# A gated cross-attention and FFN kernel: values of a quad moved one quad nearer to its scores

### What is the reference?

```python
def reference(...):
    def _L0_xattn_ref(pcd_up, pcd_down, Wq, Wk, Wv, Wskip):
        q = jnp.einsum('oc,bcn->bon', Wq, pcd_up)
        k = jnp.einsum('oc,bcm->bom', Wk, pcd_down)
        v = jnp.einsum('oc,bcm->bom', Wv, pcd_down)
        energy = jnp.einsum('bcn,bcm->bnm', q, k) / scale
        attention = jax.nn.softmax(energy, axis=-1)
        x = jnp.einsum('bnm,bcm->bcn', attention, v)
        skip = jnp.einsum('oc,bcn->bon', Wskip, pcd_up)
        return skip + x
    def _L0_ffn_ref(x, kernel, scale):
        w = kernel.astype(x.dtype) * 2.0 - 1.0
        return scale * jnp.einsum('bsi,if->bsf', x, w)
    x = x + jnp.tanh(g_xattn[0]) * _L0_xattn_ref(_layernorm(x, axis=-1), ctx_1024, ...)
    x = x + jnp.tanh(g_ffn[0]) * _L0_ffn_ref(_layernorm(x, axis=-1), L0_ffn_kernel, L0_ffn_scale)
    return x
```

### What does the change do?

It moves the skip product and the values of a quad from two quads behind its scores to one, and the FFN from three quads behind to two. The probabilities of the quad before are turned between the scores instead of behind them. The early (un-looped) quads and the tail are reordered to fit on all engines, and the first statistics of x are taken for two pairs at once from the third pair on.

```diff
--- before.py
+++ after.py
@@ -38,7 +38,6 @@
     KEY_GROUPS = CTX_PARTS
     VALUE_GROUPS = [(0, 2), (2, 4), (4, 6), (6, 8)]
     ALONE = 8
-    LATE_TURNS = (LAST - 2, LAST)
     POOL_PAIRS = (2, 3, 4, 5)
 
     with ExitStack() as stack:
@@ -89,7 +88,7 @@
         first_var_eps = sbuf("first_var_eps", [P, ALONE])
         first_rstd = sbuf("first_rstd", [P, ALONE])
 
-        ROUNDS = QUADS + 2
+        ROUNDS = QUADS + 1
         mean_var = sbuf("mean_var", [P, ROUNDS, 4, 2])
         var_eps = sbuf("var_eps", [P, ROUNDS, 4])
         minus_mean = sbuf("minus_mean", [P, ROUNDS, 4])
@@ -117,7 +116,7 @@
         gates_spread = ps_turned[:, 0:3]
         late_turned = {LAST - 1: ps_turned[:, :].rearrange("p (k m) -> p k m", k=NT),
                        LAST: ps_attn[0][:, :].rearrange("p (k m) -> p k m", k=NT)}
-        late_ffn = {9: scores_flat[0][0], 11: scores_flat[0][1], 12: scores_flat[1][0], 13: scores_flat[1][1]}
+        late_ffn = {10: scores_flat[0][0], 11: scores_flat[0][1], 12: scores_flat[1][0], 13: scores_flat[1][1]}
         last_halves = [(slice(0, N // 2), scores_flat[0][0]), (slice(N // 2, N), scores_flat[0][1])]
 
         def ffn_bank(u):
@@ -125,10 +124,7 @@
 
         def turned_bank(t, b):
 
-
-            if b == 0:
-                return ps_turned
-            return ps_ffn if t < 4 else ps_attn[1] if t not in LATE_TURNS else scores_flat[1][1]
...
@@ -265,31 +267,30 @@
             load_x_quad(1)
             load_ctx(1)
             load_ctx(2)
-            load_residual(1)
+            load_residual(0)
             load_x_quad(2)
+            sp.dma_start(signs_raw[:, :, :], signs.rearrange("(k p) f -> p k f", p=P)).then_inc(signs_loaded, 16)
             load_x_quad(3)
-            sp.wait_ge(x_loaded[3], 32)
-            sp.dma_start(signs_raw[:, :, :], signs.rearrange("(k p) f -> p k f", p=P)).then_inc(signs_loaded, 16)
             load_residual(2)
-            load_residual(0)
             load_x_quad(5)
             load_x_quad(4)
+            load_residual(1)
             for v in range(QUADS - 2):
+                if v + 6 < QUADS:
+                    load_x_quad(v + 6)
                 turn_hi(2 * v)
                 turn_hi(2 * v + 1)
                 turn_lo(2 * v)
                 turn_lo(2 * v + 1)
+                if v >= 1:
+                    store(v - 1)
                 if v + 3 < QUADS:
                     load_residual(v + 3)
-                if v + 6 < QUADS:
-                    load_x_quad(v + 6)
-                if v >= 1:
-                    store(v - 1)
+            store(QUADS - 3)
             turn_hi(LAST - 3)
+            turn_hi(LAST - 2)
             turn_lo(LAST - 3)
-            turn_hi(LAST - 2)
             turn_lo(LAST - 2)
-            store(QUADS - 3)
             store(QUADS - 2)
             store_last(sp, 0)
...
@@ -378,9 +379,7 @@
                 else:
                     pe.wait_ge(x1_ready, 2 * q)
 
-                if q >= 2:
-                    pe.wait_ge(probs_t_ready[1], 2 * q + (2 if 2 * q + 1 not in LATE_TURNS else 1))
-                if 2 <= q <= 5:
+                if 2 <= q <= 6:
                     pe.wait_ge(out_ready, 2 * q - 2)
                 for p in range(2):
                     for r, rows in enumerate(halves):
@@ -392,13 +391,10 @@
 
                 if t == 0:
                     pe.wait_ge(vals_ready, 2)
-                elif b and t in LATE_TURNS:
-                    pe.wait_ge(exp_ready, 2 * PAIRS)
-                    pe.wait_ge(probs_t_ready[1], t - 1)
-                elif t >= 4 and b and t % 2 == 0:
-                    pe.wait_ge(x1_ready, t)
                 else:
                     pe.wait_ge(probs_t_ready[b], t)
+                    if b and t % 2 == 0 and 4 <= t < LAST - 1:
+                        pe.wait_ge(out_ready, t - 3)
                 held = turned_bank(t, b)
                 for j in range(NT):
                     mm = pe.transpose(held[:, j * P:(j + 1) * P], probs[:, t % 4, b, j, :], ident[:, :])
@@ -431,13 +427,10 @@
 
                     if u == 0:
                         pe.wait_ge(signs_ready, 1)
-                        pe.wait_ge(probs_t_ready[1], 4)
-                    elif u in late_ffn:
+                    if u in late_ffn:
                         pe.wait_ge(exp_ready, 2 * LAST if u < 12 else 2 * PAIRS)
-                        if u == LAST - 2:
-                            pe.wait_ge(probs_t_ready[1], PAIRS)
                     elif u % 2 == 0:
-                        pe.wait_ge(out_ready, u - 1 if u < LAST - 1 else 11)
+                        pe.wait_ge(probs_t_ready[1], min(u + 4, PAIRS))
                     else:
                         pe.wait_ge(x1_ready, u + 2)
                 ffn_part(u, part, ffn_bank(u))
...
@@ -468,82 +461,69 @@
             make_keys(2)
             scores(2)
             make_values(2)
+            turn_probs(0, 0)
             scores(3)
             make_values(3)
-            turn_probs(0, 0)
             turn_probs(0, 1)
             turn_probs(1, 0)
+            skip(0)
...
+            turn_probs(4, 1)
+            scores(7)
+            turn_probs(5, 0)
             turn_probs(5, 1)
-
-            for q in range(4, QUADS - 1):
-                v, f = q - 2, q - 3
+            skip(2)
+            values(4)
+            values(5)
+            ffn(2, 0)
+            ffn(2, 1)
+            ffn(3, 0)
+            ffn(3, 1)
+
+            for q in range(4, QUADS):
+                v, f = q - 1, q - 2
+                turn_probs(2 * v, 0)
                 scores(2 * q)
+                turn_probs(2 * v, 1)
                 scores(2 * q + 1)
+                turn_probs(2 * v + 1, 0)
+                turn_probs(2 * v + 1, 1)
                 skip(v)
                 values(2 * v)
                 values(2 * v + 1)
-                turn_probs(2 * q - 2, 0)
                 ffn(2 * f, 0)
                 ffn(2 * f + 1, 0)
-                turn_probs(2 * q - 2, 1)
-                turn_probs(2 * q - 1, 0)
                 ffn(2 * f, 1)
                 ffn(2 * f + 1, 1)
-                turn_probs(2 * q - 1, 1)
-
-            scores(LAST - 1)
-            scores(LAST)
-            skip(QUADS - 3)
-            values(LAST - 5)
-            values(LAST - 4)
-            ffn(LAST - 7, 0)
-            turn_probs(LAST - 3, 0)
-            turn_probs(LAST - 3, 1)
-            ffn(LAST - 6, 0)
-            ffn(LAST - 7, 1)
-            ffn(LAST - 6, 1)
-            turn_probs(LAST - 2, 0)
-            turn_probs(LAST - 2, 1)
-            skip(QUADS - 2)
-            values(LAST - 3)
-            values(LAST - 2)
+
             turn_probs(LAST - 1, 0)
-            ffn(LAST - 5, 0)
+            skip(QUADS - 1)
             turn_probs(LAST - 1, 1)
             turn_probs(LAST, 0)
             turn_probs(LAST, 1)
-            skip(QUADS - 1)
-            ffn(LAST - 5, 1)
             values(LAST - 1)
-            ffn(LAST - 4, 0)
-            ffn(LAST - 4, 1)
             values(LAST)
+            ffn(LAST - 2, 0)
             ffn(LAST - 3, 0)
             ffn(LAST - 3, 1)
             turn_x1(LAST - 1)
-            ffn(LAST - 2, 0)
             ffn(LAST - 2, 1)
             turn_x1(LAST)
             ffn(LAST - 1, 0)
...
-            for q in range(4, QUADS - 1):
+            head(4)
+            head(5)
+            for q in range(4, QUADS):
+                v = q - 1
+                copy_probs(2 * v, 0)
+                copy_probs(2 * v, 1)
                 exponentials(2 * q, 0)
+                copy_probs(2 * v + 1, 0)
+                copy_probs(2 * v + 1, 1)
                 exponentials(2 * q, 1)
-                copy_probs(2 * q - 2, 0)
                 exponentials(2 * q + 1, 0)
-                copy_probs(2 * q - 2, 1)
                 exponentials(2 * q + 1, 1)
-                head(2 * q - 4)
-                copy_probs(2 * q - 1, 1)
-                copy_probs(2 * q - 1, 0)
-                head(2 * q - 3)
-            exponentials(LAST - 1, 0)
-            exponentials(LAST - 1, 1)
-            exponentials(LAST, 0)
-            copy_probs(LAST - 3, 0)
-            copy_probs(LAST - 3, 1)
-            exponentials(LAST, 1)
-            head(LAST - 5)
-            copy_probs(LAST - 2, 0)
-            head(LAST - 4)
-            copy_probs(LAST - 2, 1)
+                head(2 * v)
+                head(2 * v + 1)
             copy_probs(LAST - 1, 0)
             copy_probs(LAST - 1, 1)
+            copy_probs(LAST, 0)
             copy_probs(LAST, 1)
-            copy_probs(LAST, 0)
-            head(LAST - 3)
-            head(LAST - 2)
             late_head(LAST - 1)
             late_head(LAST)
             store_last(act, 1)
...
 
             for q in range(4, QUADS):
-                v, f = q - 2, q - 3
+                v, f = q - 1, q - 2
+                maxima(2 * q, 0)
                 result(2 * f - 1)
-                for b in range(2):
-                    maxima(2 * q, b)
-                for b in range(2):
```

(203 more changed lines are left out.)

88 lines of the change are left out of this document (42 added, 46 removed).

### What does the profiler show before the change?

The page is one execution under the profiler, slowest core; times in us unless marked ns, Lnnn a source line. Parts: engine busy times, 40 slices in busy tenths (PEclk is TensorE's granted clock), DMA queues, the critical chain, the costliest instruction groups (busy, mean ns, idle before and its releaser), DMA issues.

```text
span 106.3 us, 2377 instructions
## 1 busy us (share of the span) xinstructions
PE 98.4 (93%) x740; PEld 58.5 (55%) x740; DVE 85.4 (80%) x205; ACT 75.1 (71%) x312; POOL 78.3 (74%) x91
## 2 busy tenths in 40 slices
PE   6999999899968999899999999999999999996970
PEld 6877759755427368346744682568165273333550
DVE  1486999998999899999998998959895291879660
ACT  0433999899989999799898999798998437202200
POOL 2220499998799999999998899789978998822000
PEclk9999999999999999999999999999999999999997
DMA  3799997999102449695996664498578744765355
GB/s 79 198 232 283 330 240 209 275 230 213 35 0 49 90 89 303 120 98 151 290 285 115 182 233 88 96 215 230 57 101 231 234 78 115 198 89 143 146 193 160
DMA packets 25219, 17.82 MB, mean 168 GB/s; under 512 B 16374, under 2 KB 19190, under 8 KB 25206
## 3 DMA queue, kind: packets, MB, share of 16 engines
q1 hardware_dynamic: 24598, 17.32, 67.6%
q10 hardware_dynamic: 608, 0.34, 1.1%
HBM read 9.80 MB, written 4.19 MB: 132 GB/s over the span
## 4 chain that ended last, share of the span: by engine, by line
PE 39%; DMA 17%; DVE 15%; POOL 12%; SPq 9%; issue 4%; POOLq 0%; DVEq 0%
PE ps_attn L412 8%; DMA up<-in_x 7%; DMA x_all<-in_x 7%; PE ps_scores L368 7%; PE ps_ffn L424 6%; PE ps_attn L424 5%; POOL flat_lo L967 4%; PE ps_attn L387 4%; POOL probs L949 4%; DMA turned_hi<-flat_hi 3%; PE ps_scores L424 3%; DVE x_moments L720 3%; PE ps_turned L404 3%; POOL x_normed L959 3%; DVE x L772 3%
## 5 line engine op out<-in xcount | busy, mean ns | idle before, releaser
L561 ACT ACTIVATE probs<-ps_scores,minus_max 128x128 f32<-128x128 f32 x128 | 45.3, 390 | 2.5 <-DVE minus_max L762 2.0
L949 POOL TENSOR_TENSOR probs<-probs,inv_sums 128x512 f32<-128x512 f32 x32 | 33.0, 1044 | 2.6 <-DVE inv_sums L767 2.6
L561 ACT ACTIVATION_READ_ACCUMULATOR probs<-ps_scores,minus_max 128x1 f32 x128 | 29.4, 230 | 0.0
L762 DVE TENSOR_REDUCE minus_max<-ps_scores 128x4 f32<-128x512 f32 x32 | 20.4, 672 | 0.2 <-PE ps_scores L368 0.2
L967 POOL TENSOR_TENSOR flat_lo<-x_normed,flat_hi 128x512 f16<-128x512 f32 x14 | 16.2, 1173 | 0.0
L412 PE MATMUL ps_attn<-probs_t,vals 128*64 128x512 f32 x64 | 15.9, 608 | 0.0
L368 PE MATMUL ps_scores<-keys,up 64*128 64x128 f32 x224 | 15.2, 281 | 0.6 <-DVE up L757 0.6
L772 DVE TENSOR_TENSOR x<-ps_attn,x_all 128x512 f32<-128x512 f32 x16 | 11.0, 687 | 5.2 <-PE ps_attn L412 4.8
L368 PEld LDWEIGHTS ps_scores<-keys,up 64*128 64x128 f32 x224 | 13.3, 187 | 3.0 <-DVE up L757 1.4
L716 DVE BATCH_NORM_STATS2 x_moments<-up 128x6 f32<-128x512 f32 x16 | 10.8, 683 | 3.5 <-DMA up<-in_x 3.5
L571 ACT ACTIVATE probs_t<-ps_turned 128x512 f32<-128x512 f32 x16 | 9.6, 601 | 4.4 <-PE ps_turned L404 4.3
(11 more groups left out here) (91 smaller groups left out, 143.0 us busy)
## 6 DMA issues: line engine op xcount, KB each, us to landing
up<-in_x SPq DMA_DIRECT2D x16, 256.0 KB, 5.7
x_all<-in_x SPq DMA_DIRECT2D x7, 512.0 KB, 4.4
out<-x_all SPq DMA_DIRECT2D x6, 512.0 KB, 4.0
ctx_in<-in_ctx SPq DMA_DIRECT2D x1, 512.0 KB, 6.0
x_all<-in_x SPq DMA_DIRECT2D x2, 256.0 KB, 6.4
out<-x_all SPq DMA_DIRECT2D x2, 256.0 KB, 5.2
ctx_in<-in_ctx SPq DMA_DIRECT2D x1, 384.0 KB, 4.9
signs_raw<-in_L_ffn_kernel SPq DMA_DIRECT2D x1, 256.0 KB, 3.7
```

The source lines that it names most:

```text
L561: last = nc.scalar.activation(probs[:, t % 4, b, j, :], ps_scores[t % 2][b][:, j, :], ACT.Exp, bias=minus_max[:, t, b, j:j + 1], accum_out ...
L762: nc.vector.tensor_reduce(minus_max[:, t, b, :], ps_scores[t % 2][b][:, :, :], AX_X, ALU.max, negate=True).then_inc(max_ready, 1)
L949: nc.gpsimd.tensor_tensor(probs[:, t % 4, b, :, :], probs[:, t % 4, b, :, :], inv_sums[:, t, b, :, None].broadcast_to([P, NT, M]), ALU.mul ...
```

### How long did it take before?

| what | us |
|---|---|
| time, median of 3 (107.84 to 108.49) | 108.4 |
| the profiled execution's own time | 108.12 |
| its span | 106.3 |
| TensorE (PE) busy | 98.4 |
| VectorE (DVE) busy | 85.4 |
| GpSimd (POOL) busy | 78.3 |
| ScalarE (ACT) busy | 75.1 |
| TensorE busy in 0 to 30 us / 30 to 42 us | 28.05 / 10.76 |
| TensorE busy in 52 to 92 us (40 us) | 40.0 |
| TensorE busy in 92 to 100 us / 100 to 106.3 us | 7.11 / 2.91 |
| one head on ScalarE (mean of 14) | 0.63 |

### Did it help?

Slower: a run takes 4.2% more time than it did.

The kernel became slower: 112.4 us median (112.14 to 113.68, 4 runs) against 108.12 us before (median of 4 runs now; the 108.4 us that the prediction started from was that of 3), a ratio of 1.042 with a 95% interval of 1.037 to 1.048.

The account below looks back on a forecast made before the run. The prediction took TensorE to set the pace at 10.23 us a quad, with a ScalarE-GpSimd loop of 10.5 us exceeding it after the change: 108.4 + 1.6 - 1.0 = 109.0 us, between 106.3 and 111.0 us in 8 of 10 cases.

Parts of the forecast that it names:

- three near chances: Whole kernel: faster by over 1% 0.30, within 1% 0.31, slower by over 1% 0.39.
- TensorE's quad stays at 10.23 us: Rewritten stretch: TensorE sets the pace, 10.23 us from scores to scores; no matmul removed, so nothing comes off this path.
- a loop through divisions, rstd, normalizations, heads, four copies and two groups of exponentials: Looped quads, ScalarE and GpSimd: tighter loop of 10.5 us, 0.3 to 0.5 us over TensorE's 10.23; before, some 2 us slack.
- the excess costs 1.6 us over four quads: Looped quads: the loop's 0.3 to 0.5 us over TensorE's 10.23 us costs about 1.6 us over four quads.
- a shorter pipeline drains sooner: Tail: pipeline shorter by one quad gains about 1 us, mostly the wait for the turning DMA of pair 13.
- The counter-case: Looped quads and start: loop fits 10.23 us, 6.3 us of extra matmuls fill 3.2 us idle; ends near 106.0 us.

### Why was the prediction wrong?

The prediction was 109.0 us (106.3 to 111.0) with slower the likeliest of three near chances; measured were 112.4 us. The direction was forecast weakly; the size was wrong, and so were two steps of the mechanism: which loop sets the pace, and that TensorE's own time stays as it was.

The main cause: with the values only one quad behind their scores, every looped quad became one serial loop over all engines. A quad's value products come after the turning of its probabilities (their transpose on TensorE); its residual, statistics and rstd come after these; GpSimd's last two divisions and VectorE's normalization of the next x come after rstd; and the next quad's last turning comes after those. In the trace after, this loop repeats every 11.30 us, against 10.23 us in the kernel before, where TensorE did not wait in these quads. Before, the value products took probabilities turned a quad earlier, so the turning and the residual of one loop turn had a quad of slack between them. The loop was opened in a kernel that takes statistics one quad old, so that rstd could go ahead of GpSimd's divisions; every engine did the same work, with VectorE's order moved to fit. There the quad fell to 10.67 us with TensorE alone on the chain, the span from 110.5 to 108.5 us and the kernel to 111.1 us, a ratio to the kernel before of 1.026 instead of 1.042. No run moved VectorE's order alone. The opening gave back 0.63 of the 1.07 us by which a quad grew. Of the 2.2 us that the span still lay above the 106.3 us of before, four times the other 0.44 us are 1.8.

The other 0.44 us is TensorE's own. Point by point:

- That TensorE's quad stays at 10.23 us because no matmul is removed or added: the step failed. The matmuls are the same, but turnings now stand between the scores. In the opened kernel, without a wait, the same matmuls took 10.67 us: two scores 2.18 instead of 1.99 us, four turnings 2.05 instead of 1.91, the first FFN product 0.97 instead of 0.86. The prediction took TensorE's time from the count and not from the order.
- That a loop through divisions, rstd, normalizations, heads, four copies and two groups of exponentials, 10.5 us long, sets the pace: this was the wrong loop. With the copies cut to a quarter of their columns in the looped quads the quad stayed at 11.29 us. With the second division moved back behind the normalizations, as before the change, which the predicted loop counts as a relief of 1.0 us, the kernel took 117.0 us. The predicted terms add up to 10.5 us with a head of 0.5 us; a head took 0.63 us, and the excess over 10.23 us is 0.3 us by the one and 0.4 by the other. What I did not follow is what the same GpSimd queue releases next: the last divisions, then the turning, skip and value products, and from the values the statistics back to rstd.
- That the excess costs 1.6 us over four quads: the form was right, four rounds of an excess, and the size was not. The excess is 1.07 us a quad instead of 0.4, and 3.5 us lie between the last turnings at 51.82 and 96.22 us, the fourth quad, at 10.50 us, being shorter.
- That a shorter pipeline drains sooner and gains 1.0 us: no such gain appeared. The wait of 0.90 us for the DMA of pair 13 did go, and in the last 14.3 us of the span TensorE was not busy for 3.58 us instead of 4.28. But the loop runs on until the last pair's turning at 96.22 us, and from 92 us to there TensorE was not busy for 0.72 us. Over the whole span its idle time rose from 7.9 to 8.8 us.
- The counter-case, that the loop fits and the extra quad's matmuls fill idle time at the start, did not come about either. The scores of the first looped quad began at 41.02 us before; after, the looped quads begin at 47.46 us, later by 6.4 us, and the matmuls moved ahead of them take 6.3 us. Up to these points TensorE was not busy for 3.20 us in both kernels: none of it was filled.

My own theory after the result was mended too. I took the loop for one string of operations. Shortening one of them (measurements cut to an eighth of the columns: 11.01 us a quad; divisions to a half: 11.20 us; skip product moved between the last turnings: 11.34 us; copies to a quarter: 11.29 us) gave 0.3 us of 1.07 at most, since several arms of 11.0 to 11.3 us lie side by side: the chains of these kernels ran through GpSimd's divisions, VectorE's statistics, ScalarE's exponentials and copies, or the scores. Only opening the common part gave 0.63 us. Open remains whether TensorE's 0.44 us can be had back in this pipeline: with both scores together again in the opened kernel the scores took 1.99 us, but ScalarE then waited for the later turning, and the quad took 11.08 us.

### What carries over to other kernels?

When a pipeline is made shorter, write down for each engine's queue the loop that leads from one round back to the same instruction of the next round, through every engine, and follow each queue beyond the first consumer; a loop is priced per round, and it has to be shorter than the busiest engine's round. If shortening one link hardly helps, look for parallel arms of nearly equal length, and test by opening a link that they share. Price TensorE by runs of like products in the order in which they will stand: here four more changes a quad between weights of 128x128 and smaller ones cost 0.44 us.

### What did the runs show of the hardware?

- A busy share hides such a loop. In two quads of the kernel after TensorE counted as busy for 21.93 of 22.60 us, 97%, while the opened kernel did the same work in 10.67 us a quad. The Trainium skill, "Perfetto Trace Analysis", in its opening note, calls matmul busy time a bad metric, because matmuls are pipelined; the trace agrees: 10.96 us count as busy in a quad whose work took 10.67.
- In the kernel that measured an eighth of x1, a VectorE `tensor_scalar` of two elements a partition took 0.82 us instead of 0.17 while GpSimd divided, and ended 0.03 us after the divisions. Two normalizations of x on VectorE took 1.92 us beside divisions (in the opened kernel) and 1.38 us beside GpSimd's normalizations of x1 (in the kernel after). The Trainium skill, "SBUF — State Buffer", section "Who interferes with whom", says that VectorE in a 2-port mode and GpSimd exclude each other for the whole instruction; the 0.82 us agree with that, while of the normalizations the rows show only that they took longer. In those quads a very short instruction of VectorE became a link of GpSimd's queue.
- An order can cost TensorE time without a wait. In the opened kernel one turning (4 matmuls) took 0.44 us behind turnings or FFN products and 0.58 to 0.59 us behind scores, and a quad's matmuls together 10.67 us against 10.23 in the old order, both at a granted clock of 1.00.
